# A transformer block with window attention and top-16 cross-attention: other layouts in DRAM for parts and sums, column groups in the self-attention's products, and no hardware loops

## What was changed

- Parts: qs_d, ks_d, qc_d and kc_d hold the three parts once; the loads put the combinations together, three transfers for what was one. The writers have four part buffers for two.
- Self-attention's product: the four heads of a group go to four groups of 32 columns of TensorE and to 32 rows each of one PSUM tile; one product, one copy to SBUF and one store for each group of four heads. The weights lose their zero half.
- Denominators: one row of each head goes to den, 128 x 64 in all; its inverses (rec) are stored in DRAM and fetched, broadcast over 16 rows, into oR. Quotients of self-attention go into oTs (in the room of wm1), three of four within self-attention, on GpSimd.
- Cross-attention's denominators of three batches are inverted within that stage; the quarter sums of the first batch are fetched within it and added by VectorE at its end. Those of later batches are added within the MLP stage by GpSimd, four buffers at once.
- Keys and values of cross-attention get buffers that outlive the stage (KX, VX); the first four sets are loaded in self-attention.
- Hardware loops are written out. The context's transposes have PSUM tiles of their own. In the MLP the next batch's output projection and norm move ahead, between the products.

```diff
-        qs_d = nc.dram_tensor("qs_d", [U * HD, COMBO, L], BF16)
-        ks_d = nc.dram_tensor("ks_d", [U * HD, COMBO, L], BF16)
+        qs_d = nc.dram_tensor("qs_d", [PARTS, HD, U, L], BF16)
+        ks_d = nc.dram_tensor("ks_d", [PARTS, HD, U, L], BF16)
-        qc_d = nc.dram_tensor("qc_d", [U * HD, COMBO, L], BF16)
-        kc_d = nc.dram_tensor("kc_d", [U * HD, COMBO, LC], BF16)
+        qc_d = nc.dram_tensor("qc_d", [PARTS, U * HD, L], BF16)
+        kc_d = nc.dram_tensor("kc_d", [PARTS, U * HD, LC], BF16)
-        os_d = nc.dram_tensor("os_d", [2, U * HD, L], F32)
-        oc_d = nc.dram_tensor("oc_d", [QUADS, 2, U * HD, L], F32)
+        os_d = nc.dram_tensor("os_d", [U, 2, HD, L], F32)
+        oc_d = nc.dram_tensor("oc_d", [U, QUADS, 2, HD, L], F32)
+        rec_d = nc.dram_tensor("rec_d", [2 * B, HEADS, L], F32)
...
+        NPT = 4
...
-            dve.wait_ge(t["parted"][j % 2], at(16 * PARTS * (J // 2 * b + j // 2)))
+            dve.wait_ge(t["parted"][g % NPT], at(16 * PARTS * (g // NPT)))
...
-            for c, m in ((0, 3), (3, 2), (5, 1)):
-                a = 0 if up else PARTS - m
-                sp.dma_start(dram[bass.ds(b * C + chunk * P, P), c:c + m, c0:c0 + n],
-                             t["Pt"][j % 2][:, a:a + m, 0:n]).then_inc(t["parted"][j % 2], 16)
+            for a in range(PARTS):
+                sp.dma_start(rows_of(dram, a, b, chunk)[:, :, c0:c0 + n],
+                             t["Pt"][(J * b + j) % NPT][:, a, 0:n]).then_inc(t["parted"][(J * b + j) % NPT], 16)
+        def self_rows(dram, a, b, chunk):
+            return dram[a, :, bass.ds(b * HEADS + chunk * (P // HD), P // HD), :].rearrange("d u l -> u d l")
+        def context_rows(dram, a, b, chunk):
+            return dram[a, bass.ds(b * C + chunk * P, P), :].rearrange("(o r) l -> o r l", o=1)
+        def combinations(up):
+            return [(c, m, 0 if up else PARTS - m) for c, m in ((0, 3), (3, 2), (5, 1))]
...
-        def divide_vector(dve, t, b, k):
-            if k == 0:
-                dve.wait_ge(t["fetched"], at(32 * (b + 1)))
-            nc.vector.reciprocal(t["oR"][:, k, :], t["oL"][:, k, :]).then_inc(t["inverted"], 1)
-            if k == KC - 1:
-                dve.wait_ge(t["inverted"], at(KC * (b + 1)))
-                nc.vector.tensor_tensor(t["oT"][:, :, :], t["oU"][:, :, :], t["oR"][:, :, :], ALU.mult
-                                        ).then_inc(t["divided"], 1)
+        HB = P // HD
+        FD = HEADS * L // P
+        def fetch_sums(sp, dst, src, u0, sem_):
+            for k in range(KC):
+                sp.dma_start(dst[:, k, :], src[u0 + k * HB:u0 + (k + 1) * HB, :, :]).then_inc(sem_, 16)
+        def fetch_denominators(sp, dst, src):
+            sp.dma_start(dst, src.rearrange("u (e f) -> u e f", f=FD)).then_inc(s_den, 16)
+        def store_inverses(sp, n):
+            sp.wait_ge(s_inv, at(n + 1))
+            sp.sem_inc(s_held, 1)
+            sp.dma_start(rec_d[n, :, :].rearrange("u (e f) -> u e f", f=FD), rec[:, :]).then_inc(s_rec, 16)
+        def fetch_inverses(sp, n):
+            sp.wait_ge(s_rec, at(16 * (n + 1)))
+            sp.sem_inc(s_held, 1)
+            for k in range(KC):
+                sp.dma_start(oR[:, k, :], rec_d[n, k * HB:(k + 1) * HB, :].rearrange("h (o l) -> h o l", o=1)
+                             .to_broadcast([HB, HD, L])).then_inc(s_oR, 16)
...
-            psX = t["psX"]
+            psX = [psum(s, f"psC{k}", [P, L]) for k in range(KC)]
...
-                with eng.Fori(0, B - 1) as b:
-                    body(b, True)
-                body(B - 1, False)
+                for b in range(B):
+                    body(b, b < B - 1)
...
-                    if not start:
-                        pe.wait_ge(t["hready"], at(KC * b))
...
+        wm1 = sbuf(top, "wm1", [P, KC, 2 * HID])
+        oTs = [wm1[:, b * KC // B, b * KC % B * L:(b * KC % B + KC) * L].rearrange("p (k l) -> p k l", l=L)
+               for b in range(B)]
...
+        def load_keys(sp, u, k):
+            for c, m, a in combinations(False):
+                sp.dma_start(KX[k][c * HD:(c + m) * HD, :], kc_d[a:a + m, bass.ds(u * HD, HD), :]
+                             ).then_inc(s_lx[k], 16)
+            sp.dma_start(VX[k][:, :, 0:HD], vc_d[bass.ds(u, 1), :, :].rearrange("o p n -> p (o n)")
+                         .rearrange("p (t d) -> p t d", d=HD)).then_inc(s_lx[k], 16)
...
-            for VO in VOs:
-                nc.vector.memset(VO, 0.0).then_inc(s_set, 1)
-            dve.wait_ge(s_set, at(len(Ks) + len(VOs)))
-            for v in beside_v:
-                nc.vector.memset(v, 1.0).then_inc(s_set, 1)
...
+                def quotient(b):
+                    pool.wait_ge(s_oU, at(16 * KC * (b + 1)))
+                    pool.wait_ge(s_oR, at(16 * KC * (b + 1)))
+                    pool.sem_inc(s_held, 1)
+                    nc.gpsimd.tensor_tensor(oTs[b], oU[:, :, :], oR[:, :, :], ALU.mult).then_inc(s_divided, 1)
...
+                        nc.gpsimd.memset(VX[k][:, :, HD:2 * HD], 1.0).then_inc(s_minus, 1)
+                        pool.wait_ge(s_minus, at(2 * k + 1))
+                        nc.gpsimd.memset(KX[k][KROWS:P, :], -1.0).then_inc(s_minus, 1)
+                        pool.wait_ge(s_minus, at(2 * k + 2))
+                    if k == 1 and i >= 2:
+                        quotient(i - 2)
...
+                def drain(g):
+                    act.wait_ge(s_pv, at(g + 1))
+                    act.wait_ge(s_st[g % 2], at(16 * (g // 2)))
+                    nc.scalar.copy(OL[g % 2][:, :], psO[g % 2][:, :]).then_inc(s_ol, 1)
...
-                def product(g, y, j):
-                    n = g * G + j
-                    if j == 0:
-                        pe.wait_ge(s_vo, at(2 * (g + 1)))
-                    if j % 2 == 0:
-                        pe.wait_ge(s_ol, at(2 * g))
-                    pe.wait_ge(s_e, at(n + 1))
+                def product(g):
+                    y = g % NS
+                    pe.wait_ge(s_vo, at(g + 1))
+                    if g >= 2:
+                        pe.wait_ge(s_ol, at(g - 1))
+                    pe.wait_ge(s_e, at(G * (g + 1)))
                     for w in range(NT):
-                        mm = nc.tensor.matmul(psO[j // 2][0:4 * HD, w * P:(w + 1) * P], VO[y][:, j * NT + w, :],
-                                              W[:, j % 2, w * P:(w + 1) * P],
-                                              start=(j % 2 == 0 and w == 0), stop=(j % 2 == 1 and w == NT - 1),
-                                              skip_group_check=True)
+                        for j in range(G):
+                            c, q = j * 2 * HD, slice(w * P, (w + 1) * P)
+                            mm = nc.tensor.matmul(psO[g % 2][c:c + 2 * HD, q], VO[y][:, j * NT + w, :],
+                                                  W[:, g % 2 * G + j, q], start=True, stop=True,
+                                                  skip_group_check=True, tile_position=(0, c))
                     mm.then_inc(s_pv, 1)
...
-                        if j >= 1:
-                            product(g, k, j - 1)
+                        if j == 1 and g:
+                            product(g - 1)
...
-                            sp.dma_start(oc_d[c, :, bass.ds(u * HD, HD), :],
-                                         OL[y][c * 2 * HD:(c + 1) * 2 * HD, :]).then_inc(s_st[y], 16)
+                        sp.dma_start(oc_d[u, :, :, :, :].rearrange("c z d l -> (c z d) l"), OL[y][:, :]
...
-                        if left == NS - 1:
+                        b = (u - FIRST_SUM) // HEADS
+                        if u >= FIRST_SUM and (u - FIRST_SUM) % HEADS == 0:
                             for y in range(2):
-                                sp.wait_ge(s_st[y], at(16 * QUADS * (HEADS // 2)))
-                            fetch_part(sp, 0, 0)
-                            fetch_part(sp, 0, 1)
-                        if left in (0, 1):
-                            fetch_part(sp, 0, 3 - left)
+                                sp.wait_ge(s_st[y], at(16 * (HEADS // 2) * (b + 1)))
+                            sp.sem_inc(s_held, 1)
+                            fetch_quads(sp, b)
+                        if u > FIRST_SUM and (u - FIRST_SUM) % HEADS == 4:
+                            store_inverses(sp, B + b)
+                        if u == FIRST_SUM + 6:
+                            fetch_inverses(sp, B)
+                        if u == FIRST_SUM + 8:
+                            fetch_parts(sp, 0, (oU, odd[0], odd[1], oT))
...
+                    def step_and_inverses(u, k, i, left):
+                        step(u, k, i, left)
+                        if u > FIRST_SUM and (u - FIRST_SUM) % HEADS == 2:
+                            invert_quads(dve, (u - FIRST_SUM) // HEADS)
+                    steps(step_and_inverses)
+                    dve.wait_ge(s_part, at(16 * KC * QUADS))
+                    dve.sem_inc(s_held, 1)
```

(118 more changed lines are left out.)

193 lines of the change are left out of this document (93 added, 100 removed).

## What the kernel has to compute

```python
h = _ln(x) * (1 + sc_msa) + sh_msa
q, k, v = windows_of(roll(h @ w_qkv + b_qkv, -64))          # 4 windows of 128 rows, 16 heads
x = x + g_msa * (roll(softmax(q k^T / 4) v, 64) @ w_so + b_so)
h = _ln(x) * (1 + sc_mca) + sh_mca
scores = (h @ w_q + b_q) @ k_context^T / 4                  # (4, 16, 512, 1601)
top_s, top_i = top_k(scores, 16)
x = x + g_mca * ((softmax(top_s) @ v_context[top_i]) @ w_co + b_co)
h = _ln(x) * (1 + sc_mlp) + sh_mlp
x = x + g_mlp * ((silu(h @ w_m1[:, :1024]) * (h @ w_m1[:, 1024:])) @ w_m2 + b_m2)
```

## Where the time went without the edit

| What | Before |
|---|---|
| median of three runs | 1786.81 us |
| the profiled execution's own time | 1783.66 us |
| its span in the profile | 1781.9 us |
| busy TensorE (matmul) | 1405.1 us, 79% |
| busy VectorE | 1285.3 us, 72% |
| busy ScalarE | 1029.9 us, 58% |
| busy GpSimd | 1043.9 us, 59% |
| moved by DMA | 158.15 MB, of it 70.53 MB written to HBM |

### Its profile

The page is one execution under the profiler, slowest core; times in us unless marked ns, Lnnn a source line. Parts: engine busy times, 40 slices in busy tenths (PEclk is TensorE's granted clock), DMA queues, the critical chain, the costliest instruction groups (busy, mean ns, idle before and its releaser), DMA issues. The chain is left out here.

```text
span 1781.9 us, 36073 instructions
## 1 busy us (share of the span) xinstructions
PE 1405.1 (79%) x10454; PEld 782.0 (44%) x10454; DVE 1285.3 (72%) x6089; ACT 1029.9 (58%) x1509; POOL 1043.9 (59%) x1002
## 2 busy tenths in 40 slices
PE   6777755886553888888888888888888888369888
PEld 3554533775321444444444444444444444235555
DVE  2444435444776999999999999999999998134552
ACT  1232221333012899999999999999999998211111
POOL 0222221113133899998989998889888899344320
PEclk8898875999665899999999999999999999689999
DMA  5666674563225122222222222222222222223210
GB/s 167 186 214 211 204 219 101 136 140 96 88 94 159 32 55 54 54 54 54 54 54 54 55 55 54 54 54 55 54 54 54 54 54 81 66 87 106 82 36 12
DMA packets 240641, 158.15 MB, mean 89 GB/s; under 512 B 145591, under 2 KB 206653, under 8 KB 239933
## 3 DMA queue, kind: packets, MB, share of 16 engines
q1 hardware_dynamic: 240446, 155.95, 31.9%
HBM read 85.38 MB, written 70.53 MB: 87 GB/s over the span
## 5 line engine op out<-in xcount | busy, mean ns | idle before, releaser
L1070 DVE MAX8 cand<-S 128x8 f32<-128x101 f32 (+1 forms) x4096 | 768.5, 255 | 12.3 <-DVEq L1130 8.4
L1186 ACT ACTIVATE W<-psB 128x512 f32<-128x512 f32 (+1 forms) x832 | 468.0, 638 | 71.7 <-PE psB L1259 70.1
L1025 POOL TENSOR_SCALAR N<-S,next 128x1601 bf16<-128x1601 f32 x256 | 412.0, 1609 | 43.0 <-DVE next L1091 23.0
L1029 POOL TENSOR_SCALAR N<-N 128x1601 bf16<-128x1601 bf16 x256 | 390.9, 1527 | 49.2 <-POOL N L1025 39.4
L1168 ACT COPY S<-psS 128x1601 f32<-128x1601 f32 x256 | 389.8, 1523 | 41.7 <-PE psS L1234 30.5
L1256 PE MATMUL psB<-Q,K 99*128 99x512 bf16 (+1 forms) x832 | 320.6, 385 | 31.7 <-POOL N L1029 25.8
L1259 PE MATMUL psB<-negbig,N 128*128 128x128 bf16 (+1 forms) x3328 | 323.1, 219 | 0.0
L1234 PE MATMUL psS<-K,Q 96*128 96x512 bf16 (+1 forms) x1024 | 223.5, 342 | 113.3 <-ACT S L1168 96.4
L1259 PEld LDWEIGHTS psB<-negbig,N 128*128 128x128 bf16 (+1 forms) x3328 | 259.8, 99 | 99.8 <-issue 1.6
L1272 PE MATMUL psO<-W,VO 128*32 128x512 f32 x1536 | 205.4, 607 | 0.7 <-ACT W L1186 0.7
L368 POOL TENSOR_TENSOR Pt<-R,Pt 128x512 bf16<-128x512 f32 (+1 forms) x56 | 58.9, 1052 | 202.0 <-DVE Pt L362 202.0
(11 more groups left out here) (121 smaller groups left out, 1893.7 us busy)
## 6 DMA issues: line engine op xcount, KB each, us to landing
K<-kc_d SPq DMA_DIRECT2D x64, 300.2 KB, 2.9
oc_d<-OL SPq DMA_DIRECT2D x256, 64.0 KB
odd<-oc_d SPq DMA_DIRECT2D x24, 512.0 KB, 4.7
kc_d<-Pt SPq DMA_DIRECT2D x24, 384.0 KB, 3.4
vc_d<-vhc SPq DMA_DIRECT2D x4, 1664.0 KB, 6.8
VO<-vc_d SPq DMA_DIRECT2D x64, 104.0 KB, 3.5
cs<-in_ctx_dram SPq DMA_DIRECT2D x4, 1536.0 KB
kc_d<-Pt SPq DMA_DIRECT2D x24, 256.0 KB, 3.9
```

What stands on the lines that cost most here:

```text
L1025: nc.gpsimd.tensor_scalar(N[r][w][:, 0:LC], S[r][w][:, 0:LC], -1.0, next8[r][:, w, 7:8], ALU.mult, ALU.add).then_inc(s_half, 1)
L1029: nc.gpsimd.tensor_scalar(N[r][w][:, 0:LC], N[r][w][:, 0:LC], FAR, 0.0, ALU.min, ALU.max).then_inc(s_pick, 1)
L1070: run = nc.vector.max(cand[:, w, 8 * c:8 * c + 8], S[r][w][:, c * RUN:min(LC, (c + 1) * RUN)])
L1186: nc.scalar.activation(W[0:rows[kt], slot(k, kt), :], psB[bank(k, j)][0:rows[kt], :], ACT.Exp).then_inc(s_e, 1)
```

## Timing with the edit

Change in run time: -3.6%.

The changed kernel took 1722.22 us (median of four runs, 1718.57 to 1723.50) beside 1786.15 us for the kernel before on the same chip: a ratio of 0.9637, with a 95% interval of 0.9618 to 0.9657. The profiled execution took 1722.82 us, its span is 1721.0 us, 60.9 less than before; the prediction's likeliest case was 133 less.

What follows compares the result with a forecast made beforehand. Cross-attention, over half of the time, was taken as bound by VectorE, gains lying around it; 3 - 35 - 28 - 24 - 6 - 8 - 22 - 13 = -133, about 1654 us, range 1605 to 1700 us.

Steps and rivals of the forecast that it cites:

- likeliest case: Whole kernel: 133 us less, about 1654 us; chance of being faster 0.95.
- Self-attention: Self-attention stage, taken as bound by TensorE: the product in column groups takes some 35 us off busy time, 28 off stage.
- Division: Between self-attention and the queries: eight VectorE reciprocals, 26.2 us, for which each batch waits; -24 us.
- The way to the output projection: Stretch between self-attention and the output projection: no term in the prediction, counted as 0 us.
- Projections: Projections stage: half the bytes and four buffers remove most of VectorE's waits for part buffers; -35 us of 60 idle.
- The way to self-attention: Seam ahead of self-attention: of TensorE's 31.6 us wait for the fills, some 6 us go.
- cross-attention: Cross-attention stage, bound by VectorE: its work stays, three small sums and reciprocals are added; about +3 us.
- the way to the MLP: Seam ahead of the MLP: TensorE's 26.0 us wait for SyncE shrinks as quarter fetches move into cross-attention; -22 us.
- The ways to cross-attention: Seam ahead of cross-attention: its first keys are there already; -8 us.
- the MLP: MLP stage: gaps between batches closed by the new order, partly from a steadier clock; -13 us.
- strongest way to a slower kernel: Cross-attention: keys late behind SyncE's in-order issues; 64 steps growing 2.5 us each, 160 us, about 1814 us; chance slower 0.04.

## Looking back

### Why the prediction was right in direction and too large

The main cause of the shortfall: in self-attention the change let a set of key, query and value buffers be loaded anew only after a product that now runs half a group later, and with seven transfers for three. With four sets of buffers the stage became a round trip of 12.1 us a group of four heads (5.0 us from the scores to the copy of the product, 3.7 us until the seventh load is issued, 3.4 us until it lands) and went from 155.0 to 188.2 us, though TensorE's work shrank. With six sets for four and nothing else changed the stage took 123.2 us, and the kernel 0.9332 of the time before, for 0.9637 (each against the kernel before on its own chip); with the product alone moved back into its own group the stage took 143.7 us.

- **Self-attention, -28 predicted, +33 measured.** The step that failed: "self-attention is bound by TensorE there", from which the product's savings were taken off the stage. TensorE's share of busy time was read, and not when a set of buffers comes free. In the kernel before, V, the last load of a set, landed only 1.2 us before its use. Once TensorE needed less time a group and freed its buffers later, the load bound the stage, and TensorE waited 52.5 us for V. The saving itself was sized near: -28 on 155 is 127 us, and the stage with six sets took 123.2. But that agreement is in part luck: the product's busy time fell from 69.8 to 19.0 us there where some 35 us was taken off, and TensorE waited 14.1 us for GpSimd, held up by quotients that were not priced. The Trainium skill (TensorEngine Tiling (Array Packing), Theoretical Speedup) gives up to four times for 32 columns. The trace agrees: 32 passes in 1.08 us with six sets, 8 in 1.09 before, both in stretches with a granted clock of 1.00. The Trainium skill (DMA: Bandwidth & Descriptors, Rules for kernel authors) says to issue a transfer early, compute, and wait for it late. The trace agrees from the other side: with V issued at 339.0 us, when TensorE already stood at the scores that need it, the wait of 4.3 us is TensorE's.
- **Division, -24 predicted, -0.8 measured.** The step that failed: eight reciprocals were taken to stand in the way of each batch. In the kernel before, two of them ran at 430.4 us, still in self-attention, and two from 460.3 to 466.9 us while TensorE turned the normed rows, ScalarE made the next operand and TensorE began the queries, whose first result reached VectorE at 467.8. With six of them put back on VectorE, 20 us of work, the stage took 90.1 us beside 91.1. By the timeline the stage goes by a chain of output projection, residual, norm, transposes and query, in which TensorE, VectorE, GpSimd and ScalarE wait for each other in turn; this was read, not tried.
- **The way to the output projection, not in the sum, +15.1 measured.** The quotients (the sums times the inverted denominators) moved to GpSimd were put at nothing. The last one waits 13.9 us for the inverses' way through DRAM, and four bias additions of 3.3 us stand behind it in program order; the stage ends with them, and the next stage's weights are loaded only then. With the additions alone put ahead of that quotient the stretch took 12.7 us for 25.8.
- **Projections, -35 predicted, -55.5 measured.** The mechanism was right: late writes held VectorE, and through ScalarE TensorE. The term was mis-sized. It took 35 of 60 us of idle TensorE without saying why, and the 60 came from some 260 us where the stage had 213.0. TensorE's idle time there fell from 45.8 to 4.5 us, and its busy time from 167.2 to 153.1 us for the same 600 instructions, with a granted clock of 0.99 for 0.88; this second part was not in the term. With two part buffers for four the stage took 188.5 us, with the parts also written twice 212.4.
- **The way to self-attention, -6 predicted, -10.2 measured.** The fills gave less than the 6 us that they were to give: they took 13.9 us before and 10.1 after. The other 6.4 us came from the writes still on their way at the end of the projections, which the term left out: from there to the first fill it was 16.9 us before and 10.5 after, and 21.8 with two part buffers and the parts written twice.
- **Right:** cross-attention (+3 predicted, +0.4 measured) and the way to the MLP (-22, -21.9), where TensorE's wait for SyncE fell from 26.0 to 4.1 us. The ways to cross-attention (-8, -3.6) and the MLP (-13, -19.4) came out a little off and were read from the traces alone; which part of the change made the MLP's gain was not tried.
- The prediction's strongest way to a slower kernel, loads that come late behind SyncE's issues, did come, but in self-attention and not in cross-attention. There TensorE waits 0.9 us for loads in all, in steps of some 14.8 us (947.0 / 64).

### What to carry to other kernels

Where an engine sets a stage's pace and is made faster, first work out the next loop: add up a buffer's whole round, the issues of its loads, their landing, the time from its first use to its last, and its release, and compare that with the new period times the number of sets. Here the round was three groups and 12.1 us. With four sets that leaves a period of 12.1 us, and with six sets some 4.0 (an estimate, a third of it), under the 5.4 us that were then measured. The way from a set's last use to its next alone, 7.1 us, would have let four sets seem plenty. Work that is moved later for a better order also releases its buffers later, and work moved to an idle engine still ends a stage if it waits there in program order with other work behind it. Busy time taken off an engine counts only where that engine is the one waited for.

### What the runs showed of the hardware that was not expected

In self-attention TensorE's granted clock was 0.93 before, 0.70 in the change, where it waited 52.5 us for loads, and 0.82 with six sets; the same 1296 instructions kept it busy 105.0 us in the change and 83.7 us with six sets. The waits so went with a further loss in the work itself. In the loop shown, right after TensorE had waited 4.3 us for V, the granted clock was 0.50 from 342.8 to 346.0 us (the lower level, 1.2 GHz) and 1.00 from 346.0 to 349.9 us (2.4 GHz); the 32 passes of the product took 1.91 us in the first of these, and 1.08 with six sets at a granted clock of 1.00.

Issuing a part of the 96 rows took SyncE no less time than issuing all of them: 1.37 us for the three transfers of K in the change, about 0.46 each, and 0.35 us for the one before. Seven issues for a set took 3.2 us where three took 1.5, so splitting the load lengthened this loop.
